# A gated attention and product-key block: the attention tail done by pairs of tiles, with an output projection in fp16 parts and three stages moved within a group

## The chip, the cores and the metric

The kernel runs on 8 cores of one Trainium2 chip, one program per core. The metric is device microseconds of the slowest core; the median of three runs is 444.18 us (443.62 to 444.82). Durations below come from one profiled execution, taken on core 2.

## The reference

The block is gated cross-attention followed by a product-key expert layer. Batch 128, 64 tokens each, width 128, 16 heads of 8.

```
x = x + tanh(g_xattn) * attention(layernorm(x), ctx)
x = x + tanh(g_ffn)   * experts(layernorm(x))

attention: Q = q @ Wq.T, K = c @ Wk.T, V = c @ Wv.T, split into 16 heads
    scores = Q K^T / sqrt(8) - slope[h] * (pos_q - pos_k);  -inf where mask == 0
    e = exp(scores - max);  attn = e / (1 + sum(e));  out = (attn V) @ Wo.T
experts:   xn = batchnorm(z) over all 128*64 tokens, then top-8 product keys, gelu, weighted sum
```

The batch norm needs the statistics of all tokens, so every core computes the attention of the whole batch, and the expert layer only for its own 8 tiles of 128 tokens.

## The kernel before

The tokens are 64 tiles of 128 (two batch elements of 64 tokens), in 16 groups of four tiles. Each engine runs its own hand-written list. After a prologue (weights split into parts, groups 0 and 1 projected), every engine goes through `step(k)` for k = 0 to 67; k names the tile whose scores are computed, `g, s = divmod(k, 4)` its group and its place in it. Waits on semaphores tie the engines together.

What belongs to a tile i, step by step: TensorE writes mask and scores into PSUM banks 3 and 4 (`scores`, L902 and L908); VectorE takes the row maxima (L1212) and subtracts them (`shifted_scores`, L1189); ScalarE exponentiates (L766); a step later TensorE turns the probabilities (`probs_T`, L918) and ScalarE copies them out (L761); two steps later TensorE multiplies with the values (`values`, L930). The **tail** is what follows: `attended` on VectorE (1 added to the sum, reciprocal, product; L1195, L1197, L1200), `attn_turn` on TensorE (L937), `attn_out` on ScalarE (L722), `attn_wo` on TensorE (an fp32 product with Wo, L942), `residual` on VectorE (L1205) into `X`, and `x2_stats` on VectorE (L1110), the statistics of the second layer norm. In the kernel before the tail goes tile by tile, and `x2_stats(k - 4)` stands in step k.

What belongs to a group: x is normalised on GpSimd (L508), turned (`x_turn`, L857), copied out (L676) and projected to queries (`project_q`, L862) two to three groups ahead; keys and values likewise (L870, L879) from the context, whose fp16 parts GpSimd finishes (`c_low`, L529). Queries and keys are split into fp16 parts (`q_low` L521, `k_low` L525 on GpSimd), written to DRAM and read back in the layout of `scores`; SyncE issues those transfers in order. z, the normalised result, is made on GpSimd two groups behind, turned (`z_turn`, L890) and its batch statistics taken on VectorE (L1146).

GpSimd's list for iteration g is the piece of the order that counts here. Its first instruction, in `ln_variance(g + 1)`, waits until VectorE has done the statistics of all tiles of the groups up to g - 2; its `mask_term(g + 1)` (L535) turns four mask tiles of integers into bf16 numbers, and TensorE's first `scores` of group g + 1 waits for it:

```
wait(pool, stat2_ok, G4 * (n - 2))                 # ln_variance(n), n = g + 1
if t == 0:                                         # scores(i), first tile of group g
    pe.wait_ge(qk_in[par], 16 * QK_DMAS * (g // 2 + 1))
    pe.wait_ge(mask_ok, g + 1)
```

`ln_variance` and `ln_root` (L474 to L500) work on both layer norms at once: x of group g + 3 and z of group g - 2.

## Time and profile before

| | us |
|---|---|
| median of the runs (lowest to highest) | 444.18 (443.62 to 444.82) |
| the profiled execution: time | 444.02 |
| its span on core 2, first to last instruction | 441.9 |
| spans of the 8 cores | 433.5 to 441.9 |
| busy: VectorE / TensorE / ScalarE / GpSimd | 378.6 / 350.3 / 262.9 / 239.3 |

The span is what lies between the first and the last instruction of the core; the time of an execution is 2.1 us longer than the longest span. Busy times are sums over stages with different limits. In a timeline the first column is the start in us from the span's start, the second the duration; an instruction can start before the one ahead of it on its engine has drained, so the cost of an instruction in a dense row is the distance of two starts and not its duration. In brackets stands an engine's idle time ahead of an instruction and who ended it.

### The profile page before, as it was taken

What the parts mean: (1) busy time and instruction counts of PE and PEld (TensorE: products, weight loads), DVE (VectorE), ACT (ScalarE), POOL (GpSimd) and SP (SyncE); (2) the same over time, 40 slices, a digit from 0 to 9 for tenths busy, and PEclk for the clock granted to TensorE, in tenths of its full rate; (3) what the DMA queues carried; (4) which work ended last, traced back from release to release, by engine and by line L of the source; (5) the groups of instructions that cost most, each with busy time, mean ns of one, the idle gap of its engine ahead of it and who ended that gap; (6) DMA issues with size and microseconds to landing.
All of it is one profiled execution on the core that took longest, in us unless ns stands there. A gap on an engine that the chain in (4) does not pass through costs nothing.

```text
span 441.9 us, 15057 instructions; the slowest of 8 cores (433.5 to 441.9 us)
## 1 busy us (share of the span) xinstructions
PE 350.3 (79%) x5684; PEld 287.4 (65%) x5684; DVE 378.6 (86%) x1305; ACT 262.9 (59%) x561; POOL 239.3 (54%) x495
## 2 busy tenths in 40 slices
PE   0468999999999998999999988888694131749885
PEld 0225787787887786787787877778472031639875
DVE  5448899998999999899999989973599999999972
ACT  2147888987888887888988885550474111311110
POOL 5841758887788878778778735425113654100000
PEclk9999999998899999999999999996699565657669
DMA  6546743854754764753553435400000000000000
GB/s 166 134 126 184 197 147 73 203 139 95 180 128 86 182 151 86 180 145 104 138 130 97 115 110 118 165 3 1 1 1 1 1 1 1 1 4 1 15 15 25
DMA packets 54487, 40.33 MB, mean 91 GB/s; under 512 B 7440, under 2 KB 46352, under 8 KB 54416
## 3 DMA queue, kind: packets, MB, share of 16 engines
q1 hardware_dynamic: 54416, 39.38, 35.4%
q8 instruction: 46, 0.75, 0.8%
q14 instruction: 25, 0.20, 0.2%
HBM read 29.92 MB, written 9.18 MB: 88 GB/s over the span
## 4 chain that ended last, share of the span: by engine, by line
PE 38%; DVE 30%; ACT 17%; issue 10%; POOL 2%; DMA 2%; SPq 0%; ACTq 0%; DVEq 0%; POOLq 0%
PE PS L918 8%; PE PS L930 8%; ACT AR L766 5%; DVE A L1269 5%; PE PS L942 4%; PE PS L862 4%; DVE AR L1339 4%; ACT AR L709 4%; ACT AR L761 4%; DVE AR L1189 3%; DVE AR L1212 3%; PE PS L902 2%; PE PS L870 2%; DVE AR L1326 2%; PE PS L1077 2%
## 5 line engine op out<-in xcount | busy, mean ns | idle before, releaser
L761 ACT ACTIVATE AR<-PS 128x512 f32<-128x512 f32 x128 | 69.6, 595 | 42.8 <-PE PS L918 42.3
L1212 DVE TENSOR_REDUCE AR<-PS 128x16 f32<-128x1024 f32 x64 | 77.7, 1214 | 9.8 <-PE PS L908 9.7
L1189 DVE TENSOR_TENSOR AR<-PS,AR 128x512 f32<-128x512 f32 x128 | 82.5, 686 | 2.2
L930 PE MATMUL PS<-AR 128*64 128x18 f32 x2048 | 72.3, 213 | 13.9 <-ACT AR L761 6.6
L930 PEld LDWEIGHTS PS<-AR 128*64 128x64 f32 x2048 | 66.7, 139 | 18.9 <-ACT AR L761 11.3
L766 ACT ACTIVATE AR<-AR 128x512 f32<-128x512 f32 x128 | 73.6, 631 | 0.0
L918 PE MATMUL PS<-idf,AR 128*128 128x128 f32 x512 | 68.4, 278 | 0.7 <-issue 0.7
L918 PEld LDWEIGHTS PS<-idf,AR 128*128 128x128 f32 x512 | 59.6, 144 | 1.0 <-issue 0.8
L508 POOL TENSOR_SCALAR AR<-X,ln_mean,ln_rstd 128x128 f32<-128x128 f32 x114 | 49.9, 449 | 1.7
L1269 DVE TENSOR_TENSOR A<-AR,iota 128x4096 f16<-128x4096 f16 x16 | 36.9, 2309 | 0.0
L839 ACT ACTIVATE AR<-PS 128x512 f16<-128x512 f32 x16 | 9.4, 595 | 41.0 <-PE PS L1058 41.0
L942 PE MATMUL PS<-AR 128*128 128x128 f32 x128 | 31.9, 332 | 2.2 <-DVE X L1205 0.7
L908 PEld LDWEIGHTS PS<-AR 64*128 64x128 f16 x1024 | 27.9, 113 | 6.9 <-issue 0.5
L535 POOL TENSOR_SCALAR AR<-AR 128x512 bf16<-128x512 int32 x16 | 31.2, 1953 | 1.4
L491 POOL TENSOR_TENSOR ln_pow<-ln_var,minus_half 128x8 f32<-128x8 f32 (+1 forms) x19 | 27.9, 1467 | 1.5
L908 PE MATMUL PS<-AR 64*128 64x64 f16 x1024 | 28.6, 195 | 0.0
L902 PE MATMUL PS<-idb,AR 64*128 64x512 bf16 x128 | 26.9, 398 | 1.7 <-DMA AR<-q_d 1.3
L1058 PEld LDWEIGHTS PS<-AR,A 64*128 64x128 f16 x1024 | 18.6, 114 | 14.8 <-DVE A L1269 12.4
L1058 PE MATMUL PS<-AR,A 64*128 64x16 f16 x1024 | 19.8, 176 | 10.3 <-DVE AR L1378 9.2
L1027 PE MATMUL PS<-idh,planes 128*128 128x128 f16 x80 | 8.1, 295 | 24.4 <-POOL planes L636 13.3
L870 PE MATMUL PS<-A 128*128 128x512 f16 x48 | 14.5, 416 | 15.0 <-DVE A L1161 12.0
L529 POOL TENSOR_TENSOR A<-AR,A 128x512 f16<-128x512 f32 x13 | 15.1, 1164 | 19.7 <-ACT AR L683 19.7
(132 smaller groups left out, 748.9 us busy)
## 6 DMA issues: line engine op xcount, KB each, us to landing
AR<-k_d SPq DMA_DIRECT2D x96, 64.0 KB, 3.1
AR<-q_d SPq DMA_DIRECT2D x96, 64.0 KB, 4.2
X<-in_x SPq DMA_DIRECT2D x8, 512.0 KB, 9.2
AR<-in_ctx_T SPq DMA_DIRECT2D x16, 256.0 KB, 5.6
AR<-in_mask_T SPq DMA_DIRECT2D x8, 512.0 KB, 6.8
k_d<-AR SPq DMA_DIRECT2D x16, 256.0 KB, 2.9
q_d<-AR SPq DMA_DIRECT2D x16, 256.0 KB, 3.6
AR<-kpos_d SPq DMA_DIRECT2D x16, 128.0 KB, 5.2
```

What stands on the lines that cost most here:

```text
L508: pool.tensor_scalar(dst[:, t, :], X[:, G4 * g + t, :], ln_mean[:, n % 2, i:i + 1], ln_rstd[:, n % 2, i:i + 1], ALU.add, ALU.mult).then_in ...
L761: act.activation(e_sb[:, 512 * n:512 * n + 512], PS[:, 5 + n, :], ACT.Copy).then_inc(e_T_sb, 1)
L766: act.activation(e[:, 512 * n:512 * n + 512], e[:, 512 * n:512 * n + 512], ACT.Exp, scale=1.0 / SCORE).then_inc(probs, 1)
L902: pe.matmul(PS[:, 3 + n, :].rearrange("p (h k) -> p h k", k=S), mb[par][r, t], idb[r, r].unsqueeze(1).broadcast_to([64, HG, S]), start=Tru ...
L908: last = pe.matmul(PS[:, 3 + n, S * h:S * h + S], Qp[par][r, h].rearrange("p c s t -> p (c s) t")[:, :, t], Kp[par][r, h, t], start=False, ...
L918: last = pe.transpose(PS[:, 5 + n, c * P:c * P + P], E[i % 2][:, 2 * p:2 * p + 2, :].rearrange("p h k -> p (h k)"), idf)
L930: last = pe.matmul(PS[64 * c:64 * c + 64, 7, 18 * p:18 * p + 18], ET[i % 2][:, p, 64 * c:64 * c + 64], Vt[g % VBUFS][:, t, c, p], start=Tr ...
L942: pe.matmul(wo_place(i), aT, WoT, start=True, stop=True).then_inc(wo_ok, 1)
L1058: last = pe.matmul(PS[:, 2 * (n % RING) + a, 2 * LO * t:2 * LO * t + 2 * LO], A[r, n % A_SLOTS, u, :, k], Bm[p % 2].rearrange("p u c l k - ...
L1189: dve.tensor_tensor(E[i % 2][:, hs, :], PS[:, 3 + n, :].rearrange("p (h k) -> p h k", k=S), rows(smax[:, hs], S), ALU.subtract).then_inc(s ...
L1212: dve.tensor_reduce(smax, PS[:, 3:5, :].rearrange("p b (h k) -> p (b h) k", k=S), AX.X, ALU.max).then_inc(max_ok, 1)
L1269: dve.tensor_tensor(A[:, n % A_SLOTS], of_unit(hi16[:, p], gi).unsqueeze(2).broadcast_to(shape), iota.unsqueeze(1).broadcast_to(shape), AL ...
```

## The change

The tail goes by pairs of tiles: one reciprocal and one product for two tiles, two turns, one copy of 256 columns, one residual. The 1 in the softmax denominator is put into PSUM by a matmul of `ones` ahead of `values`, so the addition on VectorE is gone. The output projection is done in fp16: ScalarE writes the high part (`attn_out`, scaled by 16), VectorE the low part (`attn_low`, new), Wo is split once in the prologue, and three fp16 products per tile stand in place of the fp32 one. The mask value moves into the identity: `masked` has -1e30 on its diagonal, and `mask_term` only compares. And the stages move: `x_turn` from a group's fourth step to its third, `project_q` from the first step of the next group to the fourth, `z_turn` from the fourth step to the first of the next group; the copies on ScalarE, the statistics on VectorE and the order of GpSimd's iteration follow.

```diff
...
-        den = carve([P, H])
-        aT = carve([P, P])
+        den = carve([P, 2, H])
+        aP = carve([P, 2, 2 * P], F16)
...
-                pool.tensor_scalar(mb[g % 2], maskI[:, n % MASK_SLOTS, at:at + G4], 0.0, MASKED, ALU.is_equal,
-                                   ALU.mult).then_inc(mask_ok, 1)
+                pool.tensor_scalar(mb[g % 2], maskI[:, n % MASK_SLOTS, at:at + G4], 0.0, None, ALU.is_equal).then_inc(mask_ok, 1)
...
+                if g + 3 < NG:
+                    normalise_x(g + 3, range(G4))
+                    c_low(g + 3)
+                if g + 2 < NG:
+                    q_low(g + 2)
                 if g >= 2:
                     normalise_z(g - 2)
                 if g + 2 < NG:
-                    q_low(g + 2)
-                if g + 3 < NG:
-                    normalise_x(g + 3, range(0, 2))
-                if g + 2 < NG:
                     k_low(g + 2)
-                if g + 3 < NG:
-                    normalise_x(g + 3, range(2, G4))
                 if g + 1 < NG:
                     mask_term(g + 1)
-                if g + 3 < NG:
-                    c_low(g + 3)
                 number_table(g)
...
+            def attn_out(pr):
+                wait(act, attn_T, pr + 1)
+                wait(act, wo_ok, pr)
+                act.activation(aP[:, 0], PS[:, tail_bank(pr), 0:2 * P], ACT.Copy, scale=ATTN_SCALE).then_inc(attn_hi, 1)
...
+                if i % 2 == 0:
+                    wait(pe, x2_ok, i // 2 - 1)
+                    pe.matmul(PS[:, tail_bank(i // 2), 0:2 * (HD + 1) * H].rearrange("p (n e) -> p n e", e=HD + 1)[:, :, HD],
+                              idh, ones, start=True, stop=False, skip_group_check=True)
...
+            def attn_wo(pr):
+                if pr == 0:
+                    pe.wait_ge(wkv_ok, 3)
+                pe.wait_ge(attn_lo, pr + 1)
+                for j in range(2):
+                    for of_a, of_w in PRODUCTS:
+                        last = pe.matmul(wo_place(pr)[:, P * j:P * j + P], aP[:, of_a, P * j:P * j + P], WoP[:, of_w],
+                                         start=(of_a, of_w) == PRODUCTS[0], stop=(of_a, of_w) == PRODUCTS[-1])
+                last.then_inc(wo_ok, 1)
...
+                if s == 2 and g + 3 < NG:
                     pe.wait_ge(k_hi, g + 3)
                     x_turn(g + 3)
+                if s == 3 and g + 3 < NG:
+                    pe.wait_ge(v_sb, g + 3)
+                    project_q(g + 3)
...
+            weight_parts(WoP, WoT)
             dve.wait_ge(gates_ok, 1)
+            ch.link(dve.tensor_scalar(gates[:, 2:3], gates[:, 2:3], 1.0 / (ATTN_SCALE * CTX_W_SCALE), None, ALU.mult))
...
+            def attended(pr):
+                dve.wait_ge(av_ok, 2 * pr + 2)
+                o = PS[:, tail_bank(pr), 0:2 * (HD + 1) * H].rearrange("p (t h e) -> p t h e", t=2, e=HD + 1)
+                dve.reciprocal(den, o[:, :, :, HD]).then_inc(den_ok, 1)
+                dve.wait_ge(den_ok, pr + 1)
+                wait(dve, attn_T, pr)
+                dve.tensor_tensor(attn, o[:, :, :, 0:HD], rows(den, HD), ALU.mult).then_inc(attn_ok, 1)
+
+            def attn_low(pr):
+                dve.wait_ge(attn_hi, pr + 1)
+                dve.scalar_tensor_tensor(aP[:, 1], PS[:, tail_bank(pr), 0:2 * P], ATTN_SCALE, aP[:, 0], ALU.mult,
+                                         ALU.subtract).then_inc(attn_lo, 1)
...
+                if s in (1, 3) and 5 <= k:
+                    residual(k // 2 - 2)
+                if s in (1, 3) and 3 <= k < T + 2:
+                    attended(k // 2 - 1)
+                if s == 0 and g >= 3:
+                    z_statistics(g - 3)
                 if s == 0:
                     wait(dve, var_ok, min(g + 1, NG + 1))
-                if 4 <= k:
-                    x2_stats(k - 4)
...
+                if s in (0, 2) and 6 <= k <= T:
+                    for i in (k - 6, k - 5):
+                        x2_stats(i)
...
```

**GpSimd, one iteration from the last instruction of `ln_root` on.** Before (L508 normalises z and then x, L521 is `q_low`, L525 `k_low`, L535 `mask_term`, L529 `c_low`):

```order
L500 TENSOR_TENSOR ln_rstd<-ln_a,ln_pow 128x8
L508 TENSOR_SCALAR AR<-X,ln_mean,ln_rstd 128x128 x4
L521 TENSOR_TENSOR AR<-AR 128x512
L508 TENSOR_SCALAR AR<-X,ln_mean,ln_rstd 128x128 x2
L525 TENSOR_TENSOR AR<-AR 128x512
L508 TENSOR_SCALAR AR<-X,ln_mean,ln_rstd 128x128 x2
L535 TENSOR_SCALAR AR<-AR 128x512
L529 TENSOR_TENSOR A<-AR,A 128x512
```

In the changed kernel (L516 normalises x and then z, L537 is `c_low`, L529 `q_low`, L533 `k_low`, L543 `mask_term`):

```order
L508 TENSOR_TENSOR ln_rstd<-ln_a,ln_pow 128x8
L516 TENSOR_SCALAR AR<-X,ln_mean,ln_rstd 128x128 x4
L537 TENSOR_TENSOR A<-AR,A 128x512
L529 TENSOR_TENSOR AR<-AR 128x512
L516 TENSOR_SCALAR AR<-X,ln_mean,ln_rstd 128x128 x4
L533 TENSOR_TENSOR AR<-AR 128x512
L543 TENSOR_SCALAR AR<-AR 128x512
```

`c_low`, which stood behind `mask_term`, now stands ahead of it, so `mask_term` is the last of the seven.

**VectorE, from the fourth step of a group into the next group.** Before (L1212 opens a step, L1110 is `x2_stats`, L1146 the batch statistics of z):

```order
L1212 TENSOR_REDUCE AR<-PS 128x16
L1189 TENSOR_TENSOR AR<-PS,AR 128x512 x2
L1205 SCALAR_TENSOR_TENSOR X<-PS,gates,X 128x128
L1195 TENSOR_SCALAR AR<-PS 128x16
L1197 RECIPROCAL AR<-AR 128x16
L1200 TENSOR_TENSOR attn<-PS,AR 128x128
L1110 BN_STATS ln_in<-X 128x6
L1146 BN_STATS z_stats<-PS 128x6
L1212 TENSOR_REDUCE AR<-PS 128x16
```

In the changed kernel (L1243 opens a step, L1226 is `attn_low`, L1168 the batch statistics of z, L1132 `x2_stats`):

```order
L1243 TENSOR_REDUCE AR<-PS 128x16
L1226 SCALAR_TENSOR_TENSOR AR<-PS,AR 128x256
L1213 TENSOR_TENSOR AR<-PS,AR 128x512 x2
L1232 SCALAR_TENSOR_TENSOR X<-PS,gates,X 128x256
L1219 RECIPROCAL AR<-PS 128x32
L1222 TENSOR_TENSOR attn<-PS,AR 128x256
L1243 TENSOR_REDUCE AR<-PS 128x16
L1213 TENSOR_TENSOR AR<-PS,AR 128x512 x2
L1168 BN_STATS z_stats<-PS 128x6
L1132 BN_STATS ln_in<-X 128x6 x2
```

The last `x2_stats` that GpSimd's next `ln_variance` waits for stood ahead of L1146 and of the next group's first L1212; it now stands behind that step's reduce, its two subtractions and the statistics of z.

## Rows read from the trace of the kernel before

**Rows 1.** The page's first line: the span of the profiled core.

```profile
span 441.9 us, 15057 instructions; the slowest of 8 cores (433.5 to 441.9 us)
```

**Rows 2.** Windows from tile 8's L1212 to tile 52's, and to tile 63's.

```profile
66.70:247.67 180.97, 173.20 (x2959) 144.96 (x2959) 169.96 (x404) 157.49 (x345) 144.88 (x268) 0.97 0.55 134
247.67:290.72 43.05, 37.98 (x696) 32.37 (x696) 40.02 (x92) 29.47 (x66) 21.03 (x53) 1.00 0.40 109
```

**Rows 3.** Timeline of VectorE, tiles 28 to 31: start, duration, instruction, idle before.

```profile
150.34 1.21 DVE L1212 TENSOR_REDUCE AR<-PS 128x16 f32<-128x1024 f32 x1
...
152.79 0.34 DVE L1205 SCALAR_TENSOR_TENSOR X<-PS,gates,X 128x128 f32<-128x128 f32 x1
...
153.74 0.28 DVE L1110 BATCH_NORM_STATS2 ln_in<-X 128x6 f32<-128x128 f32 x1
...
154.46 1.23 DVE L1212 TENSOR_REDUCE AR<-PS 128x16 f32<-128x1024 f32 x1 [0.24 <-PE PS L908]
...
161.86 0.47 DVE L1104 BATCH_NORM_STATS2 ln_in<-X 128x6 f32<-128x128 f32 x2
...
165.85 0.68 DVE L1146 BATCH_NORM_STATS2 z_stats<-PS 128x6 f32<-128x512 f32 x1
166.45 1.21 DVE L1212 TENSOR_REDUCE AR<-PS 128x16 f32<-128x1024 f32 x1
```

**Rows 4.** Timeline of TensorE, same group: mask matmuls that open tiles 29 and 32.

```profile
153.76 0.39 PE L902 MATMUL PS<-idb,AR 64*128 64x512 bf16 x2
...
165.32 0.39 PE L902 MATMUL PS<-idb,AR 64*128 64x512 bf16 x2
```

**Rows 5.** Timeline of GpSimd, one iteration, the same group.

```profile
150.34 0.21 POOL L474 TENSOR_TENSOR ln_mean<-ln_in 128x8 f32<-128x8 f32 x1
...
159.75 1.16 POOL L525 TENSOR_TENSOR AR<-AR 128x512 f16<-128x512 f32 x1 [1.09 <-ACT AR L689]
...
161.85 1.95 POOL L535 TENSOR_SCALAR AR<-AR 128x512 bf16<-128x512 int32 x1
165.32 1.17 POOL L529 TENSOR_TENSOR A<-AR,A 128x512 f16<-128x512 f32 x1 [1.52 <-ACT AR L683]
166.45 0.21 POOL L474 TENSOR_TENSOR ln_mean<-ln_in 128x8 f32<-128x8 f32 x1
```

**Rows 6.** Timeline of VectorE, the statistics of tile 59.

```profile
294.12 0.28 DVE L1110 BATCH_NORM_STATS2 ln_in<-X 128x6 f32<-128x128 f32 x1
```

**Rows 7.** Timeline of GpSimd, the instruction that waited for it.

```profile
294.55 0.20 POOL L474 TENSOR_TENSOR ln_mean<-ln_in 128x4 f32<-128x4 f32 x1 [9.33 <-DVE ln_in L1110]
```

**Rows 8.** Groups by line and shape: count, busy us, mean ns, idle before.

```profile
L942 PE MATMUL PS<-AR 128*128 128x128 f32 x128 | 31.9, 332 | 2.2 <-DVE X L1205 0.7 <-ACT AR L722 0.4
L535 POOL TENSOR_SCALAR AR<-AR 128x512 bf16<-128x512 int32 x16 | 31.2, 1953 | 1.4
...
L879 PE MATMUL PS<-A 128*128 128x128 f16 x192 | 14.8, 232 | 0.0
...
L1384 DVE SCALAR_TENSOR_TENSOR AR<-PS,gates,X 128x256 f32<-128x256 f32 x4 | 1.9, 480 | 4.0 <-PE PS L1077 4.0
...
L1140 DVE SCALAR_TENSOR_TENSOR AR<-PS,AR 128x256 f16<-128x256 f32 x4 | 1.5, 420 | 1.6 <-ACT AR L687 1.6
...
L610 POOL TENSOR_SCALAR AR<-AR 128x256 f16<-128x256 uint16 x2 | 0.8, 405 | 5.7 <-DVE AR L1339 5.7
```

**Rows 9.** Timeline of SyncE's queue: issues of key and query transfers.

```profile
150.29 3.79 SPq L367 DMA_DIRECT2D AR<-k_d  x6
...
154.78 4.22 SPq L381 DMA_DIRECT2D AR<-q_d  x6
...
161.00 0.33 SPq L357 DMA_DIRECT2D k_d<-AR  x1
...
163.91 3.11 SPq L367 DMA_DIRECT2D AR<-k_d  x5
```

**Rows 10.** DMA issues of the page: size, median us from issue to landing.

```profile
AR<-q_d SPq DMA_DIRECT2D x96, 64.0 KB, 4.2
```

More of the change, by code:

```diff
@@ L150, in gated_block @@
         ln_b = sb("ln_b", [P, 2 * G4])
+        ones = sb("ones", [P, 2 * H], F16)
         minus_half = sb("minus_half", [P, 1])
@@ L297, in of_unit, with tail_bank, wo_place @@
             return ap[:, Q32 * gi:Q32 * gi + Q32].rearrange("p (u k) -> p u k", k=PACK)
-        def wo_place(i):
-            return PS[:, 7, 2 * P:3 * P] if i < T - 4 else PS[:, 4, 0:P]
+        def tail_bank(pr):
+            return (7, 0)[pr % 2]
+        def wo_place(pr):
+            return PS[:, tail_bank(pr), 2 * P:4 * P]
         def x_stats_at(g):
@@ L452, in _ @@
             pool.memset(idf, 0.0).then_inc(ids, 1)
-            pool.memset(idb, 0.0).then_inc(ids, 1)
+            pool.memset(masked, 0.0).then_inc(ids, 1)
             pool.memset(idh, 0.0).then_inc(ids, 1)
             pool.wait_ge(ids, 3)
-            for m in (idf, idb, idh):
-                pool.affine_select(out=m, in_=m, compare_op=ALU.not_equal, fill=1.0, base=0,
+            for m, fill in ((idf, 1.0), (masked, MASKED), (idh, 1.0)):
+                pool.affine_select(out=m, in_=m, compare_op=ALU.not_equal, fill=fill, base=0,
                                    pattern=[[-1, P]], channel_multiplier=1).then_inc(ids, 1)
             pool.memset(minus_half, -0.5).then_inc(ids, 1)
+            pool.memset(ones, 1.0).then_inc(ids, 1)
             for par in range(2):
@@ L767, in step @@
                                        scale=1.0 / SCORE).then_inc(probs, 1)
-                if 3 <= k < T + 3:
-                    attn_out(k - 3)
+                if s in (0, 2) and 4 <= k < T + 3:
+                    attn_out(k // 2 - 2)
+                if s == 1 and g + 3 < NG:
+                    c_high(g + 3)
             for k in range(T + 4):
@@ L1190, in shifted_scores, with residual @@
                                       rows(smax[:, hs], S), ALU.subtract).then_inc(shifted, 1)
[L1192 to L1205 removed]
+            def attended(pr):
[9 more added lines that the diff above has]
+                                         ALU.subtract).then_inc(attn_lo, 1)
+            def residual(pr):
+                dve.wait_ge(wo_ok, pr + 1)
+                xi = X[:, 2 * pr:2 * pr + 2, :]
+                dve.scalar_tensor_tensor(xi, wo_place(pr).rearrange("p (t d) -> p t d", t=2), gates[:, 2:3], xi, ALU.mult,
                                          ALU.add).then_inc(x2_ok, 1)
@@ L1209, in step @@
                 g, s = divmod(k, G4)
+                if s == 3:
+                    for i in (k - 1, k):
+                        if i + 2 * XPIECE < T:
+                            x_stats(i + 2 * XPIECE)
                 if k < T:
@@ L1213, in step @@
                                       ALU.max).then_inc(max_ok, 1)
+                if s in (1, 3) and 5 <= k:
+                    attn_low(k // 2 - 2)
                 if k < T:
@@ L1217, in step @@
                     c_low(2)
-                if 4 <= k < T:
-                    residual(k - 4)
-                if 2 <= k < T + 2:
-                    attended(k - 2)
-                if k >= T:
-                    residual(k - 4)
+                if s in (1, 3) and 5 <= k:
+                    residual(k // 2 - 2)
+                if s in (1, 3) and 3 <= k < T + 2:
+                    attended(k // 2 - 1)
+                if s == 0 and g >= 3:
+                    z_statistics(g - 3)
                 if s == 0:
                     wait(dve, var_ok, min(g + 1, NG + 1))
-                if 4 <= k:
-                    x2_stats(k - 4)
-                for i in ((k,), (k,), (k, k + 1), ())[s]:
-                    if i + 2 * XPIECE < T:
-                        x_stats(i + 2 * XPIECE)
-                if s == 3 and g >= 2:
-                    z_statistics(g - 2)
+                if s in (0, 2) and 6 <= k <= T:
+                    for i in (k - 6, k - 5):
+                        x2_stats(i)
+                if k == T + 1:
+                    for i in (T - 4, T - 3):
+                        x2_stats(i)
+                if s == 2:
+                    for i in (k - 2, k - 1):
+                        if i + 2 * XPIECE < T:
+                            x_stats(i + 2 * XPIECE)
+                if k == T + 3:
+                    for i in (T - 2, T - 1):
+                        x2_stats(i)
+                    z_statistics(NG - 2, 1)
             for k in range(T + 4):
```

115 lines of the change are left out of this document (49 added, 66 removed).

## The prediction

> **What bounds the kernel now.** I read the spans first, then the windows by stage, then the timelines of one group on every engine, then the groups by line and shape for prices.
>
> The profiled execution has a span of 441.9 us [rows 1] and a time of 444.02, 0.16 under the median of 444.18; the sum is made against 444.02. Three stretches matter: up to tile 8's reduce (66.70 us), from there to tile 52's (180.97 us, eleven groups of four tiles, 16.45 each), and from tile 52's to tile 63's (43.05 us) [rows 2]. After that come 151.2 us (441.9 - 290.72) of drain and expert layer, which the change hardly touches.
>
> In the eleven groups TensorE and VectorE are both busy over 93% of the time [rows 2]. In the timeline of VectorE there is next to no idle time: reduce follows reduce, and the group of tiles 28 to 31 takes 166.45 - 150.34 = 16.11 us [rows 3]. The mean of 16.45 is above that because TensorE was granted 0.97 of its clock over the stretch [rows 2]. GpSimd is not the bound: its iteration has 1.09 and 1.52 us of idle time for ScalarE, and `mask_term` ends at 161.85 + 1.95 = 163.80, 1.52 us before TensorE opens the next group with the mask matmul at 165.32 [rows 4, 5]. That 1.52 us is the number to keep in mind: the mask is needed there, once a group.
>
> **The change on VectorE and TensorE: a gain of about 1.3 us a group, if nothing else ends later.** Before, residual, addition, reciprocal and product take 153.74 - 152.79 = 0.95 us a tile, 1.90 a pair [rows 3]. After, a pair has four instructions: product and `attn_low` at the 0.42 us of L1140 (256 columns out of PSUM), residual at the 0.48 of L1384 (same shape), and a reciprocal of 32 numbers, at most the 0.28 of a small L1110 [rows 3, 8]. That is 1.60 us; two neighbours overlap by 2 x 0.28 - 0.47 = 0.09 [rows 3], so 1.24 in a dense row. Saved: 0.66 a pair, 1.3 a group; VectorE's group goes from 16.11 to 14.8. On TensorE the fp32 projection costs 31.9 / 64 = 0.50 us a tile, 1.0 a pair, and six fp16 products 6 x 14.8 / 192 = 0.46 [rows 8]; the `ones` matmul of 32 columns takes back a part of the 0.54. TensorE falls with VectorE and is not what ends last. ScalarE has one copy less per pair: nothing on the path, as it is busy 157.49 of 180.97 us [rows 2]. The split of Wo and one more scaling in the prologue are three small VectorE instructions, under 3 x 0.42 us; they run while TensorE projects the queries of group 2 between the first two tiles, and cost up to 1.3 if that cover is missing. I take 0 up to tile 8.
>
> **The change on GpSimd: a new cycle that ends later than all this.** By the order of the instructions, two things move at once. VectorE's `x2_stats` for the last two tiles of group g - 2 now stands in the first step of group g, behind reduce, subtractions and the statistics of z; `ln_variance(g + 1)` waits for it. And `mask_term(g + 1)` now has `c_low` ahead of it, so everything that GpSimd does in an iteration lies between that wait and the mask on which TensorE's next group waits. From mask to mask, for an iteration with all its parts (g = 2 to 12, eleven of them):
> - mask matmul to VectorE's reduce: 154.46 - 153.76 = 0.70 [rows 3, 4];
> - reduce and subtractions 152.79 - 150.34 = 2.45, statistics of z 166.45 - 165.85 = 0.60, two `x2_stats` 0.47 (L1104 x2): 3.52 [rows 3];
> - VectorE to GpSimd: 294.55 - (294.12 + 0.28) = 0.15 [rows 6, 7];
> - GpSimd from `ln_variance` to the mask: 161.85 - 150.34 - 1.09 of idle = 10.42, and `c_low` 166.45 - 165.32 = 1.13 [rows 5]: 11.55. `q_low`, `k_low` and the eight normalisations are in it, only in another order; the inputs of each from ScalarE are there by then;
> - `mask_term` itself: m;
> - GpSimd to TensorE: 0.15, as the other way.
>
> Together 16.07 + m. No row shows m, a compare alone. Above is L535, compare and product on the same 512 integers, 1.95 us; below is L610, two products on 256 integers in 0.405 us [rows 8], twice that for 512: 0.81, or 0.61 if the 0.20 us of a tiny instruction [rows 7] is paid once. L535 is nearer (same size, types and compare), and the removed product is one of its two operations; I take 1.4, above the middle of the ends. **A group then takes 17.47 us**, 1.4 more than the 16.11 of today, though VectorE needs only 14.8: every engine stands about 2 us at each group's start, and GpSimd itself waits some 4 us for the statistics.
>
> On the price of m a rule speaks. The Trainium skill, GPSIMD Engine Reference, section 3.1, puts a loop body of up to two operations at 1.03 cycles an element, port-bound; at 1.2 GHz an estimate of 0.44 us for 512. The trace has 1.95 us for L535, which is such a body, so here the measurement decides against it for the two-operation form; for one operation no row decides. By the page, with the 0.20 us of a tiny instruction added, m would be 0.64 and the time 442.2.
>
> SyncE's queue is moved past too: `k_low` ends 15.9 us after a group's opening (0.70 + 3.52 + 0.15 + 11.55); now it ends at 159.75 + 1.16 = 160.91, 11.7 us after the opening at 165.32 - 16.11 = 149.21 [rows 4, 5]. From the store of the keys to the first read back are 163.91 - 161.00 = 2.91, the reads of keys and queries are issued in 154.78 + 4.22 - 150.29 = 8.71, the last lands 4.2 later [rows 9, 10]: 31.7, where the operands are needed after two groups, 34.9. Hidden by 3.2 us, so nothing; longer issues would add from there on.
>
> **The sum.** Tiles 8 to 52: 11 x 17.47 = 192.2 in place of 180.97: +11.2. Tiles 52 to 63: GpSimd has no x and no context left to prepare, its iteration is shorter by `c_low` and four normalisations, and VectorE's gain shows: two groups of 14.8 less the statistics of x, which end with group 11 (two of 0.47), 13.9, with 0.25 for the coupling to TensorE, and three steps of 10.1 (13.9 less 2.45 and 1.24): 38.4 in place of 43.05: -4.65. Drain: the last pair's statistics come after as many hand-overs as the last tile's now; 0. Net +6.6: **450.6 us**. With m at its ends: 11 x 18.02 gives 456.6, 11 x 16.88 gives 444.1.
>
> **Rivals.**
> 1. *The compare alone is cheap.* Same cycle, other price: m from 0.61 to 0.81, a group 16.68 to 16.88, 441.9 to 444.1. This ends on the other side: below m = 0.70 the gain at the end (4.65) outweighs the eleven groups, and the kernel is faster by over 0.3%. For it: L610 at 0.405. Against it: L535 takes 4.8 times as long for twice the elements, so the compare or the form is what costs. Chance 0.15.
> 2. *GpSimd is not held.* If its list runs further ahead than I think, VectorE's 14.8 holds, 11 x 14.8 = 162.8, -18.2 and -4.65: 421. For it: both busy engines lose work. Against it: the wait of `ln_variance` names exactly the last statistics of that step, and the iteration of [rows 5] has no slack but 2.6 us of waits. Chance 0.07.
> 3. *The mask price does not fall* (m near 1.95): the upper end, 456.6. It belongs to the forecast's range, with about a fifth of its chance.
>
> Between rival 1 and the forecast (m from 0.81 to 1.1) lie 444.1 to 447.3, chance 0.10; the forecast (m from 1.1 to 1.95) has 0.68.
>
> **How the numbers follow.** A measurement of this kernel can tell about 0.3%, 1.3 us: faster means under 442.85, slower over 445.5. Faster: 0.07 of rival 2 and 0.09 of rival 1. Same: the rest of rival 1, 0.06, and half of the piece between, 0.05. Slower: 0.73. The range takes rival 1 whole and the upper end of m: 441.9 to 456.6; rival 2 is left out.
>
> **What would show it.** Right: TensorE idle some 2 us before the first mask matmul of each group from tile 12 to tile 52, ended by GpSimd's mask instruction; GpSimd idle about 4 us before `ln_variance`, ended by VectorE's `x2_stats`; groups of some 17.5 us there and of 14 at the end; the mask instruction between 1.1 and 1.95 us. Wrong: groups of 15 us, TensorE not waiting for GpSimd; a mask instruction under 0.8 us; or TensorE's wait at the group's start ended by a transfer, which would make the DRAM trip and not the mask the cause.

## The result and the profile after

| | us |
|---|---|
| changed kernel, median of 4 runs (lowest to highest) | 461.12 (457.00 to 462.73) |
| kernel before, beside it | 444.11 (443.62 to 444.82) |
| ratio (95% interval) | 1.0368 (1.0298 to 1.0437) |
| profiled execution: time, span on core 4 | 462.73, 460.9 |
| spans of the 8 cores | 446.6 to 460.9 |

The change makes the kernel 17 us slower. The forecast was 450.6 with a range of 441.9 to 456.6: the sign was right, the size was not, and the time lies outside the range. Some executions of either kernel run a few per cent longer, with one half of the cores at a lower granted clock; the ratios here and below leave them out, the medians do not.

The span, and the windows up to tile 8's reduce, from there to tile 52's, and to tile 63's, all on the profiled core 4 (columns as in [rows 2]: window and its length, busy us of TensorE, its weight loads, VectorE, ScalarE and GpSimd, then the granted clock):

```profile
span 460.9 us, 14858 instructions; the slowest of 8 cores (446.6 to 460.9 us)
```

```profile
36.90:68.90 32.00, 30.32 (x460) 22.91 (x461) 26.02 (x46) 27.62 (x57) 14.68 (x24) 0.89 0.63 157
68.90:267.50 198.60, 179.64 (x3022) 148.86 (x3022) 160.48 (x315) 154.12 (x322) 139.05 (x267) 0.93 0.46 121
267.50:308.14 40.64, 37.52 (x717) 32.45 (x718) 37.69 (x69) 28.04 (x58) 19.89 (x52) 1.00 0.46 126
```

VectorE's work in the eleven groups fell from the 169.96 us of [rows 2] to 160.48, as the pairs should make it, and yet the stretch grew from 180.97 to 198.60. The fall is 0.86 us a group, where 1.3 was forecast.

**The cycle.** VectorE from the opening of the group of tiles 44 to 47 to the next opening (start, duration, instruction, idle before; L1243 is the reduce, L1168 the statistics of z, L1132 `x2_stats`; the rows from 235.10 on are the four instructions of a pair, L1226, L1232, L1219 and L1222, with the subtractions between):

```profile
230.52 1.23 DVE L1243 TENSOR_REDUCE AR<-PS 128x16 f32<-128x1024 f32 x1 [2.12 <-PE PS L913]
231.78 1.29 DVE L1213 TENSOR_TENSOR AR<-PS,AR 128x512 f32<-128x512 f32 x2
232.99 0.69 DVE L1168 BATCH_NORM_STATS2 z_stats<-PS 128x6 f32<-128x512 f32 x1
233.59 0.47 DVE L1132 BATCH_NORM_STATS2 ln_in<-X 128x6 f32<-128x128 f32 x2
...
235.10 0.42 DVE L1226 SCALAR_TENSOR_TENSOR AR<-PS,AR 128x256 f16<-128x256 f32 x1
235.44 1.28 DVE L1213 TENSOR_TENSOR AR<-PS,AR 128x512 f32<-128x512 f32 x2
236.63 0.48 DVE L1232 SCALAR_TENSOR_TENSOR X<-PS,gates,X 128x256 f32<-128x256 f32 x1
237.02 0.35 DVE L1219 RECIPROCAL AR<-PS 128x32 f32<-128x32 f32 x1
237.40 0.42 DVE L1222 TENSOR_TENSOR attn<-PS,AR 128x256 f32<-128x256 f32 x1
237.75 1.22 DVE L1243 TENSOR_REDUCE AR<-PS 128x16 f32<-128x1024 f32 x1
...
247.90 1.22 DVE L1243 TENSOR_REDUCE AR<-PS 128x16 f32<-128x1024 f32 x1 [2.10 <-PE PS L913]
```

GpSimd in the same time (L482 opens `ln_variance`, L537 is `c_low`, L533 `k_low`, L543 `mask_term`):

```profile
228.20 1.52 POOL L543 TENSOR_SCALAR AR<-AR 128x512 bf16<-128x512 int32 x1
234.21 0.21 POOL L482 TENSOR_TENSOR ln_mean<-ln_in 128x8 f32<-128x8 f32 x1 [4.49 <-DVE ln_in L1132]
...
240.50 1.17 POOL L537 TENSOR_TENSOR A<-AR,A 128x512 f16<-128x512 f32 x1
...
244.46 1.16 POOL L533 TENSOR_TENSOR AR<-AR 128x512 f16<-128x512 f32 x1
245.59 1.52 POOL L543 TENSOR_SCALAR AR<-AR 128x512 bf16<-128x512 int32 x1
```

TensorE at the end of it (L907 is the mask matmul):

```profile
244.13 1.08 PE L867 MATMUL PS<-AR 128*128 128x512 f32 x2
247.22 0.39 PE L907 MATMUL PS<-masked,AR 64*128 64x512 bf16 x2 [2.01 <-issue]
```

Read them as a ring. The mask instruction ends at 245.59 + 1.52 = 247.11; 0.11 later TensorE opens the group (the view names no engine for that wait; that TensorE waits for the mask is what experiments 1 and 3 put to the test); 0.68 later VectorE reduces; its `x2_stats` lets GpSimd start 3.69 us after the reduce; 11.38 us later comes the next mask instruction. 0.11 + 0.68 + 3.69 + 11.38 + 1.52 = 17.38 us, while VectorE stands 2.1 us and GpSimd 4.49. That is the cycle that was forecast, at 17.47.

**What was not in the forecast.** On core 0, a group that keeps the cycle, then one that takes 19.60 us, then another that keeps it (windows, columns as above):

```profile
152.30:169.70 17.40, 15.18 (x276) 12.78 (x277) 14.64 (x29) 13.84 (x29) 12.17 (x24) 1.00 0.66 160
169.70:189.30 19.60, 19.60 (x276) 16.10 (x277) 14.95 (x30) 12.89 (x27) 12.20 (x24) 0.74 0.34 95
189.30:206.70 17.40, 15.22 (x276) 12.71 (x277) 14.65 (x29) 15.14 (x32) 12.17 (x24) 1.00 0.55 156
```

Inside the long one (the mask matmul on TensorE, then windows again):

```profile
169.02 0.39 PE L907 MATMUL PS<-masked,AR 64*128 64x512 bf16 x2 [1.75 <-issue]
```

```profile
167.30:169.00 1.70, 0.00 (x0) 0.01 (x1) 0.52 (x2) 1.52 (x4) 1.62 (x2) 1.00 0.38 143
169.00:170.50 1.50, 1.48 (x26) 1.37 (x27) 0.79 (x1) 0.00 (x0) 0.00 (x0) 1.00 0.77 193
170.50:180.80 10.30, 10.30 (x110) 8.19 (x110) 6.64 (x13) 5.28 (x11) 5.57 (x16) 0.50 0.38 90
```

TensorE stands still at the opening, runs on at full clock for 1.5 us, and is then granted half, the lower of its two levels (1.2 GHz; the full one is 2.4), for 10.3 us. The instructions are the same 276. Of the 104 groups of four tiles from tile 8 to tile 60 on the eight cores, 16 have a granted clock of 0.71 to 0.78, one to three on every core; undisturbed otherwise, such a group takes 19.6 us in place of 17.4. In 14 of the 16 the clock falls right behind the group's opening, where TensorE stood 1.75 to 2.02 us; six more falls are shorter, 3.4 us each.

The second thing is late transfers. On core 4 ScalarE, which turns the context into fp16 parts, and TensorE at the opening of the last group:

```profile
96.98 0.63 ACT L686 ACTIVATE A<-AR 128x512 f16<-128x512 f32 x1 [4.13 <-DMA AR<-in_ctx_T]
```

```profile
296.94 0.39 PE L907 MATMUL PS<-masked,AR 64*128 64x512 bf16 x2 [2.16 <-DMA AR<-q_d]
```

The group around the first takes 22.74 us, the longest of all; the clock was at half for some 10 us in it too.

Since late loads and clock falls strike single cores, stages are compared as means over the eight cores (from the starts of the reduces in the timelines; the last column is the span):

| us | to tile 0 | to 8 | to 52 | to 63 | rest | mean span |
|---|---|---|---|---|---|---|
| before | 34.1 | 32.0 | 179.1 | 42.1 | 150.8 | 438.0 |
| after | 35.3 | 31.0 | 195.8 | 40.3 | 151.4 | 453.9 |
| `c_low` back (below) | 35.1 | 31.0 | 180.3 | 39.8 | 152.1 | 438.3 |
| both orders put back | 35.3 | 31.1 | 168.4 | 41.1 | 151.8 | 427.7 |
| openings filled | 34.7 | 31.1 | 190.8 | 39.6 | 152.4 | 448.6 |

### The profile page after: what moved, and what is told of

Read it like the earlier page. It is cut to its first block, busy times and chain, and to the rows that moved or that the text cites. A ratio compares the mean times of both kernels' runs of the same rounds, so it can differ in the third digit from the quotient of the medians.

```text
span 460.9 us, 14858 instructions; the slowest of 8 cores (446.6 to 460.9 us)
## 1 busy us (share of the span) xinstructions
PE 358.7 (78%) x5780; PEld 292.3 (63%) x5780; DVE 366.0 (79%) x1180; ACT 258.7 (56%) x529; POOL 231.5 (50%) x496
## 4 chain that ended last, share of the span: by engine, by line
PE 43%; DVE 23%; issue 10%; DMA 9%; SPq 7%; POOL 4%; ACT 2%; DVEq 0%; POOLq 0%; ACTq 0%
PE PS L923 9%; PE PS L938 9%; DVE A L1309 5%; DVE AR L1379 4%; SPq L388 3%; PE PS L907 3%; DMA AR<-q_d 3%; PE PS L867 3%; PE PS L913 3%; SPq L374 3%; DVE AR L1366 2%; PE PS L1099 2%; DMA AR<-in_ctx_T 2%; PE PS L955 2%; DVE AR L1335 2%
## 5 line engine op out<-in xcount | busy, mean ns | idle before, releaser
L1243 DVE TENSOR_REDUCE AR<-PS 128x16 f32<-128x1024 f32 x64 | 78.1, 1220 | 44.5 <-PE PS L913 44.4
L923 PE MATMUL PS<-idf,AR 128*128 128x128 f32 x512 | 74.1, 291 | 2.0 <-issue 2.0
L938 PE MATMUL PS<-AR 128*64 128x18 f32 x2048 | 73.8, 216 | 0.8 <-issue 0.8
L516 POOL TENSOR_SCALAR AR<-X,ln_mean,ln_rstd 128x128 f32<-128x128 f32 x114 | 49.6, 449 | 1.9
L907 PE MATMUL PS<-masked,AR 64*128 64x512 bf16 x128 | 29.1, 407 | 22.5 <-issue 14.4
L482 POOL TENSOR_TENSOR ln_mean<-ln_in 128x8 f32<-128x8 f32 (+1 forms) x19 | 4.1, 216 | 81.7 <-DVE ln_in L1132 74.2
L907 PEld LDWEIGHTS PS<-masked,AR 64*128 64x128 bf16 x128 | 7.3, 94 | 48.7 <-issue 35.8
L913 PEld LDWEIGHTS PS<-AR 64*128 64x128 f16 x1024 | 29.2, 115 | 6.8 <-issue 1.6
L913 PE MATMUL PS<-AR 64*128 64x64 f16 x1024 | 30.4, 199 | 0.0
L1080 PEld LDWEIGHTS PS<-AR,A 64*128 64x128 f16 x1024 | 18.6, 114 | 15.2 <-DVE A L1309 13.6
L537 POOL TENSOR_TENSOR A<-AR,A 128x512 f16<-128x512 f32 x13 | 15.2, 1168 | 23.2 <-ACT AR L687 23.2
L713 ACT ACTIVATE AR<-PS 64x256 f32<-64x256 f32 x64 | 25.5, 399 | 0.6
```

The source lines that it names most:

```text
L516: pool.tensor_scalar(dst[:, t, :], X[:, G4 * g + t, :], ln_mean[:, n % 2, i:i + 1], ln_rstd[:, n % 2, i:i + 1], ALU.add, ALU.mult).then_in ...
L907: pe.matmul(PS[:, 3 + n, :].rearrange("p (h k) -> p h k", k=S), mb[par][r, t], masked[r, r].unsqueeze(1).broadcast_to([64, HG, S]), start= ...
L913: last = pe.matmul(PS[:, 3 + n, S * h:S * h + S], Qp[par][r, h].rearrange("p c s t -> p (c s) t")[:, :, t], Kp[par][r, h, t], start=False, ...
L923: last = pe.transpose(PS[:, 5 + n, c * P:c * P + P], E[i % 2][:, 2 * p:2 * p + 2, :].rearrange("p h k -> p (h k)"), idf)
L938: last = pe.matmul(PS[64 * c:64 * c + 64, tail_bank(i // 2), at + 18 * p:at + 18 * p + 18], ET[i % 2][:, p, 64 * c:64 * c + 64], Vt[g % VB ...
L1080: last = pe.matmul(PS[:, 2 * (n % RING) + a, 2 * LO * t:2 * LO * t + 2 * LO], A[r, n % A_SLOTS, u, :, k], Bm[p % 2].rearrange("p u c l k - ...
```

## The experiments

Theory: the ring of mask, scores, statistics and GpSimd's list sets the group, because of two moves of order, not because of the pairs. Rivals: a transfer sets it, or the new tail or the moved stages do. Later, for the part of the loss that the ring doesn't explain: clock falls, or late transfers. Each result is against the kernel before, run on the same chip; what is labelled an edit is against the changed kernel unless said otherwise.

**1. `c_low` behind the mask again.**

```diff
                     normalise_x(g + 3, range(G4))
-                    c_low(g + 3)
...
                     mask_term(g + 1)
+                if g + 3 < NG:
+                    c_low(g + 3)
```

> The changed kernel with c_low put back behind mask_term, nothing else. Theory (the cycle from the late statistics through GpSimd to the mask sets the group): c_low's 1.13 us leave the cycle, so groups of tiles 8 to 52 fall from 17.4 to about 16.3 us, in all 11 x 1.1 = 12 us less than the changed kernel, 445 to 450 us. Rival (transfers that arrive late set the group): no group changes, 457 to 462 us.

Measured 444.62 us (443.15 to 449.43), ratio 1.0027 (0.9977 to 1.0078); undisturbed groups of 16.25 to 16.31. The ring shortened by just the length of `c_low`: 17.4 - 1.13 = 16.3. One instruction of 1.16 us in another place is worth 16.5 us of the time, a little more than the forecast of 445 to 450 allowed. In the mean of tiles 8 to 52 it is 15.5 us: 11 x 1.13 = 12.4 are the ring, and the other 3.1 are clock falls and late transfers, which this run has fewer of. TensorE stands 0.89 us at an opening in place of 2, and no group is granted less than 0.83 of the clock.

**2. `x2_stats` of a pair back in the step in which its residual is done.**

```diff
-                if s in (0, 2) and 6 <= k <= T:
-                    for i in (k - 6, k - 5):
+                if s in (1, 3) and 5 <= k:
+                    for i in (k - 5, k - 4):
                         x2_stats(i)
```

(and the two last pairs' calls ahead of the drain go with it.)

> The changed kernel with x2_stats of a pair moved from the step after the residual into the residual's own step, nothing else. Theory (the wait of ln_variance for late statistics starts the cycle): GpSimd starts about 3.5 us earlier in each group, the mask is ready before TensorE wants it, and the group is set by VectorE and TensorE at 14.8 to 15.6 us; TensorE no longer idles at a group's start and its clock stays up: 428 to 438 us, under the kernel before. Rival (the pairing itself or the late transfers cost the time): 450 us or more.

Measured 441.54 us (438.86 to 453.20), ratio 0.993 (0.9885 to 0.9976), over the forecast of 428 to 438; undisturbed groups of 15.7. GpSimd's wait for the statistics has shrunk from 4.49 us to 0.6, but a second ring took over. In the list of waits of core 0 (times in all, count, longest), and in GpSimd's timeline:

```profile
POOL A L537 <- ACT AR L687: 43.2, 13, 16.3
```

```profile
197.57 1.53 POOL L543 TENSOR_SCALAR AR<-AR 128x512 bf16<-128x512 int32 x1
...
208.16 1.17 POOL L537 TENSOR_TENSOR A<-AR,A 128x512 f16<-128x512 f32 x1 [2.13 <-ACT AR L687]
...
213.28 1.52 POOL L543 TENSOR_SCALAR AR<-AR 128x512 bf16<-128x512 int32 x1
```

`c_low` waits for ScalarE's high part of the context, 2.13 us in this group, and the mask stands behind it; from mask to mask are 15.71. The expectation missed this: it took VectorE's list as the next bound.

**3. The mask ahead of `c_low`, with the statistics as late as in the change.**

```diff
                     normalise_x(g + 3, range(G4))
+                if g + 1 < NG:
+                    mask_term(g + 1)
+                if g + 3 < NG:
                     c_low(g + 3)
...
-                if g + 1 < NG:
-                    mask_term(g + 1)
```

> The changed kernel with mask_term moved ahead of c_low on GpSimd, the late statistics kept. Theory: the mask no longer ends last; what ends last is then the trip of the keys through DRAM, as k_low ends 1.5 us later than now (17.4 us after the group's opening, plus 2.9, 8.7 and 4.2 us is 33.2 for two groups): groups of 16.6 us, about 450 us, and TensorE's wait at a group's start ended by a transfer and not by the mask. Rival (GpSimd's mask is not what TensorE waits for): groups stay at 17.4.

Measured 459.99 us (457.56 to 462.42), ratio 1.0368 (1.0263 to 1.0472). A miss for both: on most cores groups go by turns, 15.2 to 15.3 and then 16 to 23.7. The waits of core 4 name the transfer of the context:

```profile
ACT A L687 <- DMA AR<-in_ctx_T: 22.8, 6, 7.2
```

The ring of the mask is gone: with it no group could take 15.3. A longer one through SyncE seems to take its place, as `k_low` is last, so the key store and the loads queued behind it go out late; experiments 9 to 12 are on that.

**4. The kernel before, with nothing but `x2_stats` one tile later.**

```diff
-                if 4 <= k:
-                    x2_stats(k - 4)
+                if 5 <= k:
+                    x2_stats(k - 5)
+                if k == T + 3:
+                    x2_stats(T - 1)
```

> The kernel before with x2_stats one step later (the tile of five steps ago in place of four), nothing else. Theory: the late statistics alone are enough to make GpSimd's mask end last: 0.70 + 2.45 + 0.95 + 0.28 + 0.15 + 10.42 + 1.95 + 0.15 = 17.05 us a group in place of 16.1, eleven times, so about 10 us more than the kernel before, 452 to 456 us. Rival (the pairing or the moved stages cause the loss): within 2 us of the kernel before.

Measured 459.54 us (456.27 to 460.40), ratio 1.0321 (1.0233 to 1.0409); groups of 17.0. The old kernel, with its old tail, loses 15 us by this one move of statistics: the ring needs no pairs. The groups are as forecast (17.05), the time is above the range. In the mean of the cores tiles 8 to 52 take 187.7 us, 8.6 more than before, which is about half of what the change adds there; 2.5 more lie behind tile 63, and no run took those apart.

**5. Both orders put back** (edits 1 and 2 together).

> The changed kernel with both: x2_stats in the residual's own step, and c_low behind mask_term. With the early statistics alone a group took 15.7 us, and GpSimd waited in c_low for ScalarE's c_high ahead of the mask. Theory (a second cycle, from the group's opening through c_high, c_low, q_low, z, k_low to the mask, set the 15.7): with c_low behind the mask that cycle is gone and VectorE and TensorE set the group at the 15.2 to 15.3 us seen in every second group of the run with the mask early: eleven times 0.4, 435 to 438 us. Rival (15.7 is VectorE's and TensorE's own): no change, 440 to 443 us.

Measured 432.73 us (429.68 to 435.63), ratio 0.9706 (0.9632 to 0.9780): better than both kernels, 28.4 us under the change, and under the forecast of 435 to 438. GpSimd, one iteration:

```profile
168.90 1.52 POOL L543 TENSOR_SCALAR AR<-AR 128x512 bf16<-128x512 int32 x1
170.40 1.16 POOL L537 TENSOR_TENSOR A<-AR,A 128x512 f16<-128x512 f32 x1
173.82 0.21 POOL L482 TENSOR_TENSOR ln_mean<-ln_in 128x8 f32<-128x8 f32 x1 [2.26 <-DVE ln_in L1133]
...
184.12 1.53 POOL L543 TENSOR_SCALAR AR<-AR 128x512 bf16<-128x512 int32 x1
```

The window of tiles 8 to 52 on core 4:

```profile
66.80:234.50 167.70, 167.54 (x3023) 139.43 (x3023) 159.84 (x316) 153.10 (x322) 139.70 (x267) 1.00 0.55 144
```

TensorE is busy throughout (167.54 of 167.70) and the groups take 15.2 us. That is what the rest of the change is worth, pairs, fp16 projection, cheaper mask and moved stages together, once no hand-over on GpSimd is in the way; so none of these is the cause of the loss.

**6, 8. SyncE's loads ahead of its stores**, on kernel 5 and on the change. The loads of context, mask and x went ahead of the stores of queries and keys:

```diff
+            load_ctx(3)
             for g in range(NG):
-                if g + 3 < NG:
-                    load_ctx(g + 3)
                 if g + 1 < NG:
                     k_operands(g + 1)
                     q_operands(g + 1)
-                if g + 2 < NG:
-                    q_to_dram(g + 2)
-                    k_to_dram(g + 2)
+                if g + 4 < NG:
+                    load_ctx(g + 4)
                 if g % 2 == 0 and g // 2 + 1 < T // XPIECE:
                     load_mask(g // 2 + 1)
                     if g // 2 + 3 < T // XPIECE:
                         load_x(g // 2 + 3)
+                if g + 2 < NG:
+                    q_to_dram(g + 2)
+                    k_to_dram(g + 2)
```

> As the run before, and on SyncE's queue the loads of context, mask and x stand ahead of the stores of queries and keys instead of behind them. Theory (the store of the keys waits for k_low and holds the loads behind it, so that a context lands late): groups of 17 to 20 us on some of the cores go, and the slowest core is nearer to the median one: 431 to 436 us. Rival (the long groups come from TensorE's clock or the memory alone): within 2 us of the run before.

> The changed kernel with the loads of context, mask and x ahead of the stores of queries and keys on SyncE's queue, nothing else. Theory: ScalarE no longer waits for a context (4.1 us in group 3 of the slowest core), groups over 20 us go, those of 17.4 and 19.5 stay, as the mask still sets them: 454 to 459 us. Rival (the late transfers set the group): groups of 15 to 16 us, 440 us.

Measured 452.87 us (450.91 to 456.66), ratio 1.0162 (1.0104 to 1.0220), and 467.62 (464.38 to 468.03), ratio 1.045 (1.0364 to 1.0536): both worse than without the edit, by 20 and 6.5 us, and above what theory and rival gave. Kernel 5 had next to no late loads to cure (waits for a context of 0.5 us at most from tile 8 on), and now the stores are late. Core 4 of kernel 6:

```profile
ACT AR L693 <- DMA q_d<-AR: 19.2, 9, 5.7
```

ScalarE may not overwrite the query parts until their store has landed; kernel 5 has no such wait on this core.

**7. The openings filled.** TensorE writes seven products of 512 columns into the bank that the mask matmul will start anew, as soon as it is free:

```diff
+                if t == 0 and 3 <= g <= 13:
+                    pe.wait_ge(shifted, 2 * i)
+                    for _ in range(7):
+                        pe.matmul(PS[:, 3, :].rearrange("p (n k) -> p n k", k=P), idh,
+                                  idh.unsqueeze(1).broadcast_to([P, 4, P]), start=True, stop=True, skip_group_check=True)
                 if t == 0:
                     pe.wait_ge(qk_in[par], 16 * QK_DMAS * (g // 2 + 1))
```

> The changed kernel, where TensorE does seven products of 512 columns with the identity into a bank that the mask overwrites, while it waits for the mask at the opening of groups 3 to 13. Theory (the idle time at a group's opening lets the granted clock fall to 0.5, and a fall costs 2.1 us): no fall between tiles 12 and 52, groups of 19.5 us become 17.4, about two falls a core less: 455 to 459 us. Rival (the falls have another cause): groups of 19.5 us stay, 459 to 463 us.

Measured 458.02 us (453.31 to 465.05), ratio 1.0236 (1.0157 to 1.0314): within the forecast of 455 to 459, but only 3 us under the change, with overlapping intervals, so the effect is read from the stages. TensorE on core 0, and the window of tiles 8 to 52 there:

```profile
162.74 1.08 PE L867 MATMUL PS<-AR 128*128 128x512 f32 x2
163.66 1.67 PE L904 MATMUL PS<-idh 128*128 128x512 f16 x7
165.83 0.39 PE L912 MATMUL PS<-masked,AR 64*128 64x512 bf16 x2 [0.49 <-issue]
```

```profile
62.70:253.40 190.70, 184.19 (x3099) 147.13 (x3100) 159.91 (x314) 154.67 (x324) 139.03 (x267) 1.00 0.46 125
```

The idle time is 0.49 us instead of some 2, the granted clock rounds to 1.00 in every one of the 104 groups, and no group takes 19.6. Work without any use takes 5.0 us off the mean of tiles 8 to 52 (195.8 to 190.8), and what is left is the bare cycle: 190.7 on five of the eight cores.

**9, 10, 11. The loads between the two stores**, on the change, on kernel 7, and on kernel 3:

```diff
+            load_ctx(3)
             for g in range(NG):
-                if g + 3 < NG:
-                    load_ctx(g + 3)
...
                 if g + 2 < NG:
                     q_to_dram(g + 2)
-                    k_to_dram(g + 2)
+                if g + 4 < NG:
+                    load_ctx(g + 4)
                 if g % 2 == 0 and g // 2 + 1 < T // XPIECE:
                     load_mask(g // 2 + 1)
                     if g // 2 + 3 < T // XPIECE:
                         load_x(g // 2 + 3)
+                if g + 2 < NG:
+                    k_to_dram(g + 2)
```

> The changed kernel, with the loads of context, mask and x issued between the store of the queries and the store of the keys. Theory (a context load that stands behind the late key store comes late now and then; a store of the queries that stands behind the loads was what the other order lost): no group above 19.7 us in tiles 12 to 52 but those with a clock fall, ScalarE's wait for the context in the loop gone, the store of the queries not waited for; the falls stay, so 454 to 460 us against 461. Rival (the order in the queue is not what makes the loads late, the transfers are): groups of 20 and more stay, 459 to 464.

> The same, with the seven extra products at the opening of groups 3 to 13. Theory (clock falls and late loads are all that the forecast left out of the main loop): every core takes 190.5 to 191.5 us for tiles 8 to 52 and the slowest core 448 to 452, so 450 to 454 us, the forecast's 450.6 near its lower end. Rival (the slowest core is set by something else): as with the extra products alone, 455 to 460.

> The changed kernel with the mask ahead of the context's low part, and the loads between the two stores. Theory (there the long groups, every second one, came from the context load behind the key store, as ScalarE's 22.8 us of waits for it say): all groups 15.2 to 15.6 us, tiles 8 to 52 in 168 to 171, 433 to 438 us. Rival (the late trip of the operands itself makes them long): every second group stays at 17 or more, 450 to 460 us.

Measured 464.78 us (462.94 to 466.32), ratio 1.0431 (1.0375 to 1.0486); 461.80 (461.48 to 464.07), 1.0362 (1.0312 to 1.0413); 470.18 (467.75 to 471.73), 1.0562 (1.0515 to 1.0609). The theory on SyncE's order fell in all three: none of the kernels is faster than without the edit, and all are slower than the rivals gave (459 to 464, 455 to 460, 450 to 460). SyncE's queue shows what the order costs. First the change on core 4 (L364 stores the keys, L350 loads the mask, L374 reads the keys back), then kernel 11 on core 3:

```profile
158.38 0.33 SPq L364 DMA_DIRECT2D k_d<-AR  x1
158.76 0.42 SPq L350 DMA_DIRECT2D AR<-in_mask_T  x1
160.89 4.61 SPq L374 DMA_DIRECT2D AR<-k_d  x6
```

```profile
159.07 0.45 SPq L350 DMA_DIRECT2D AR<-in_mask_T  x1
159.56 0.44 SPq L345 DMA_DIRECT2D X<-in_x  x1
161.07 0.33 SPq L364 DMA_DIRECT2D k_d<-AR  x1
167.60 3.67 SPq L374 DMA_DIRECT2D AR<-k_d  x6
```

From the store to the first read back, which waits until the store has landed, are 160.89 - 158.38 = 2.51 us with the large loads behind it, and 167.60 - 161.07 = 6.53 with them ahead. These two are no exceptions: from tile 8 to 52 on all cores, the store lands 2.2 us after its issue in the median of the change's 88, and 6.2 us (4.7 to 8.9) in the 32 of kernel 11 that have context, mask and x ahead; with the context alone ahead it is 3.3. By the prediction's sum the trip of the keys has 3.2 us to spare in a clean group of the change; the loads take 4. Of the 3.3 us that kernel 10 loses against kernel 7 in tiles 8 to 52, 2.3 lie in tiles 8 to 11; why the others of these kernels lose as much as they do was not taken apart.

**12. Kernel 3 without the two large loads in the loop.**

```diff
-                sp.dma_start(maskI[:, n % MASK_SLOTS], mask_T[:, XPIECE * n:XPIECE * n + XPIECE, :]).then_inc(in_m[n], 16)
+                m = XPIECE if n < MASK_SLOTS else 1
+                sp.dma_start(maskI[:, n % MASK_SLOTS, 0:m], mask_T[:, XPIECE * n:XPIECE * n + m, :]).then_inc(in_m[n], 16)
...
-            load_x(2)
+            for n in range(2, T // XPIECE):
+                load_x(n)
...
-                    if g // 2 + 3 < T // XPIECE:
-                        load_x(g // 2 + 3)
```

> The changed kernel with the mask ahead of the context's low part, SyncE's order as in the change, but the two large loads of every second iteration out of the loop: x is loaded whole ahead of it, and from the fourth mask piece on only one tile of eight is loaded (the other seven keep the older piece's mask, so that part of the masking is left out). Theory (those two loads, in the same queue, make the context behind them late, and the trip of the keys): groups 15.2 to 15.6 us, tiles 8 to 52 in 168 to 173 us, ScalarE's wait for the context gone after the start; the start itself is some 10 to 15 us longer. Rival (the key store itself comes too late for what stands behind it): every second group stays at 17 to 20 us, tiles 8 to 52 over 180.

One run, 459.06 us, 9 of it from the longer start (40.4 us from tile 0 to 8 in the mean in place of 31.3). Tiles 8 to 52 take 178.9 us in the mean of the cores, against 186.6 in kernel 3: between the 168 to 173 of the theory and the rival's 180 and more. So by this run the two loads are a part of what makes kernel 3 slow, and not all of it. From tile 8 on ScalarE waits for the context no more on core 0, and once, 1.4 us, on core 4 (on core 2 once, 2.8); in what remains long, TensorE waits for the operands (core 0):

```profile
PE PS L908 <- DMA AR<-q_d: 16.1, 7, 3.9
```

With `k_low` as last of the list the trip takes 31.7 + 1.5 = 33.2 us by the prediction's own sum, and two groups of 15.3 are 30.6. So about 16.6 a group was to be expected of the trip alone; 178.9 / 11 is 16.3. That the trip is what remains fits these numbers, but no run shortened the trip to show it.

## Why the prediction missed, by its own steps

**The two moves and the cycle: right.** Every link is where it was put: 0.68 for 0.70, 3.69 for 3.52 + 0.15, 11.38 for 11.55, the mask 1.52 for 1.4, 0.11 for 0.15. Kernel 7 shows the sum bare: 190.7 us for the eleven groups against 192.2, ten of 17.39 and the first, still ahead of the full cycle, of 16.85. Experiments 1 and 2 show that the loss needs both moves, as undoing either gives it back, and experiment 4 that the later statistics alone set up the same ring in the old kernel, whose mask takes 1.95 us.

**The price of the mask: between the ends, nearer the upper.** The instruction with the compare alone takes 1.52 us, against 1.95 with the product. The Trainium skill, GPSIMD Engine Reference, section 3.1, puts loop bodies of up to two operations at one rate; by the estimate made from it the mask would have taken 0.64. Here the second operation costs 0.43 us, and one alone is over twice that estimate. Rival 1 fell by this.

**The pairs on VectorE: right in direction.** The four instructions of a pair take 0.34 + 1.12 = 1.46 us in the dense rows of the cycle above (235.10 to 235.44 and 236.63 to 237.75), not 1.24, the reciprocal of 32 numbers 0.35 and not 0.28 at most; so a group saves 0.88 us and not 1.3. And "TensorE falls with VectorE and is not what ends last" does not hold once the ring is gone: in kernel 5 a group takes 15.2 us, not 14.8, and TensorE is busy in nearly all of it, VectorE in 159.84 / 11 = 14.5. In the change the ring hides both.

**The sum over tiles 8 to 52: the step that failed.** It read "11 x 17.47 = 192.2 in place of 180.97: +11.2". In the mean of the cores it is 179.1 to 195.8, +16.7. Three terms make the difference:
- The base: 180.97 was the stretch of the profiled core, with clock falls of its own in it, and an undisturbed cycle was set against it. Against the mean of the cores, 179.1, the same cycle is 1.9 more.
- The eleven groups were priced 1.4 us too high together (192.2 for 190.8).
- All eleven groups were taken at full clock and with every transfer in time: 5.0 missed. 14 groups of 19.58 to 20.43 with a low clock, 2.2 us each, are 14 x 2.2 / 8 = 3.9 us a core; of the rest, 1.1, the group of 22.74 is 5.3 / 8 = 0.7, and the few of about 18 most of what remains. "Every engine stands about 2 us at each group's start" stood in the prediction, but the sum has no term for TensorE paying for standing still: that is what experiment 7 showed. The Trainium skill, TensorE: Matmul & The Clock Gate, section "A second HAM failure mode: psum-queue depth-cycling", tells of a kernel in which TensorE pauses so often between groups of products that its clock falls and rises again; the trace here agrees, with 0.50 granted for 10.3 us after a gap of 1.75.

**"Hidden by 3.2 us, so nothing": right for a clean group only.** In most groups the mask ends the opening. But 3.2 us is less than what two large loads ahead of the store take from the trip, 4.0 in experiment 11, and even with the loads behind it the last group on core 4 opened 2.16 us late for `AR<-q_d`. The prediction counted what is queued on SyncE ahead of the key reads; the context load that goes out behind the late key store it didn't. That this order made the context of the 22.74 group late is argued: the orders tried in 6 and 8 to 11 made other transfers late and cured nothing.

**Tiles 52 to 63: 38.4 forecast, 39.2 in the undisturbed cores, 40.3 in the mean.** The gain at the end is 1.8 us, not 4.65. Of the difference, 1.0 is again the base (43.05 for a mean of 42.1); 0.8 is the size (39.2 for 38.4; the three last steps, 13.9 less 2.45 and 1.24, are 10.2 and not the 10.1 put into the sum), and 1.1 are two more clock falls on core 3, which takes 45.9 us here, and late operands on others. Start and drain were taken at 0 and came to +0.2 and +0.6.

Together, in means: +0.2 + 16.7 - 1.8 + 0.6 = 15.7 of the 15.9 us. The range failed for the same reason: its upper end held only the price of the mask, which came out near where it was put, and nothing for clock falls, late transfers or a smaller gain at the end.

What stays open: what decides which of the openings is followed by a clock fall (16 of the 104 groups had one), and what sets the slowest core. The slowest is 4.0 us above the mean of the eight in 33 runs of the kernel before and 4.9 above in the four of the change, and no run here took that apart. No version of SyncE's order that moves the context load alone was tried.

## What to carry to other kernels

When a change reorders an engine that isn't the bound, draw the ring: from the instruction that the next group waits for, back through its list to the wait that opens the list, and through the other engines to the start. An operation that is put between that wait and that instruction costs its full length in every group, 11 x 1.13 = 12.4 us here for one instruction, and 16.5 with the clock falls and late transfers that came with it; putting it behind, and the producer of the wait earlier, turned a loss of 17 us into a gain of 12.5. And price the idle time that such a ring leaves: here TensorE lost half of its clock for a while in 16 of 104 groups, some 4 us of a core's time. Look too at what is issued from the ring's end: a late store goes out late together with all that stands behind it in its queue.

## What the runs showed of the hardware

- Gaps of 1.75 to 2.02 us, once a group, were followed by a fall of TensorE's granted clock to half for 10.3 us in 14 of 104 groups; in two more the fall came elsewhere in the group. With gaps of 1.36 us (experiment 4, groups of 17.0; the opening of a group, the whole group and the fall, on core 0) the clock fell to half too, in 11 of 104 groups, all on three of the cores, but for 3.4 us each; most such groups take 17.5. With 0.5 us (experiment 7) no group went below 1.00.

```profile
103.01 0.39 PE L902 MATMUL PS<-idb,AR 64*128 64x512 bf16 x2 [1.36 <-issue]
```

```profile
103.70:121.27 17.57, 17.00 (x271) 14.08 (x271) 15.48 (x38) 13.67 (x30) 13.06 (x26) 0.90 0.41 118
104.80:108.20 3.40, 3.40 (x13) 2.52 (x13) 2.69 (x9) 1.78 (x4) 0.56 (x4) 0.51 0.29 82
```

- A fall to half for 10.3 us costs only 2.2 us of a group of the ring, not half of 10.3: about 2 us of the difference is idle time on TensorE that the group had to give. In tiles 52 to 55 of the change, where an undisturbed group takes 14.4 us and has next to no such time, a fall of the same length cost 4.6 (core 3):

```profile
262.11:281.14 19.03, 18.90 (x273) 16.06 (x273) 14.08 (x25) 11.39 (x24) 8.68 (x19) 0.73 0.39 111
```

- A store of 256 KB that stands behind the load of a context (256 KB) and of a piece of mask and one of x (512 KB each) landed 4 us later than one that stood ahead of them (6.53 and 2.51 us to the read that waits for it).
